# A ring of eight fetched tiles, and written-out loops, in the feed-forward stage of a graph layer

## The diff under test

The fetched tiles go through eight places (`FRING`) instead of four, so that eight fetches are issued ahead of the first send, and tile t+8 is fetched behind send t. The room comes from `fout`, the tiles of the sums, which moves from `gath` into `trow`, the float16 tiles that are free by then; `fyT` moves behind the ring. The hardware loops of TensorE, ScalarE and VectorE over the tiles are written out. The value of the tile's bin is loaded into a register ahead of the waits of its product (on VectorE it was ahead of the wait already), the barrier instruction of each product is replaced by one ahead of all tiles, and ScalarE waits for the product of tile t-2 before it copies tile t.

```diff
--- before.py
+++ after.py
@@ -26,6 +26,7 @@
 VROWS = R * NPAD
 K_BINS = 8
 FT = 28
+FRING = 8
 BINS = [-1.5, -1.0, -0.5, 0.0, 0.5, 1.0, 1.5]
 RND = 12582912.0
 YS = 512.0
@@ -152,13 +153,13 @@
         ind, scan = (gf[:, b0 + D + ECP * i:b0 + D + ECP * (i + 1)] for i in range(2, 4))
         braw = gf[0:NW, b0:b0 + D]
 
-        frow = gath[:, 0:4 * 4 * D].rearrange("p (s n) -> p s n", s=4)
-        fyT = gath[:, 8192:8192 + 2 * 2 * D].rearrange("p (s n) -> p s n", s=2)
-        fout = gath[:, 10240:10240 + 4096].bitcast(F32).rearrange("p (s n) -> p s n", s=4)
+        frow = gath[:, 0:FRING * 4 * D].rearrange("p (s n) -> p s n", s=FRING)
+        fyT = gath[:, FRING * 4 * D:(FRING + 1) * 4 * D].rearrange("p (s n) -> p s n", s=2)
         xin = gath[:, 8192:12288].bitcast(F32).rearrange("p (s n) -> p s n", s=4)
         ftmp = gath[:, 12288:16384].bitcast(F32).rearrange("p (s n) -> p s n", s=4)
 
         trow = sb("trow", [P, 4, 2 * D], F16)
+        fout = trow[:, :, :].rearrange("p s n -> p (s n)").bitcast(F32).rearrange("p (s n) -> p s n", s=4)
         wstage = sb("wstage", [P, DK, P], F32)
         bias = sb("bias", [P, 2, D], F32)
 
@@ -300,7 +301,7 @@
         f_used = sem("f_used")
         f_perm = sem("f_perm")
         f_idx = sem("f_idx")
-        f_got = [sem(f"f_got{i}") for i in range(4)]
+        f_got = [sem(f"f_got{i}") for i in range(FRING)]
         f_tr = sem("f_tr")
         f_yT = sem("f_yT")
         f_mm = sem("f_mm")
@@ -431,9 +432,9 @@
             pool.wait_ge(f_x1, 16 * NT)
 
             def fetch(t):
-                pool.indirect_dma_start(out=frow[:, t % 4, :].bitcast(I32), out_offset=None, in_=rows.ap(),
+                pool.indirect_dma_start(out=frow[:, t % FRING, :].bitcast(I32), out_offset=None, in_=rows.ap(),
                                         in_offset=bass.IndirectOffsetOnAxis(ap=fgi[:, t:t + 1], axis=0)
-                                        ).then_inc(f_got[t % 4], 16)
+                                        ).then_inc(f_got[t % FRING], 16)
 
             def send(t):
                 pool.wait_ge(f_add, t + 3)
@@ -441,12 +442,12 @@
                                         in_=fout[:, t % 4, :], in_offset=None,
                                         bounds_check=N - 1, oob_is_err=False).then_inc(f_out[t % 4], 16)
 
-            for t in range(4):
+            for t in range(FRING):
                 fetch(t)
             for t in range(FT):
                 send(t)
-                if t + 4 < FT:
-                    fetch(t + 4)
+                if t + FRING < FT:
+                    fetch(t + FRING)
             for u in range(4):
                 pool.wait_ge(f_out[u], 16 * (FT // 4))
 
@@ -595,10 +596,11 @@
                 for u in range(STEPS):
                     norm_high(i, u, True)
 
-            with act.Fori(0, FT // 4) as i:
-                for u in range(4):
-                    act.wait_ge(f_tr, 4 * i + u + 1)
-                    nc.scalar.copy(fyT[:, u % 2, :], pj[u % 2][:, :].bitcast(F16)).then_inc(f_yT, 1)
+            for t in range(FT):
+                act.wait_ge(f_tr, t + 1)
+                if t >= 2:
+                    act.wait_ge(f_mm, t - 1)
+                nc.scalar.copy(fyT[:, t % 2, :], pj[t % 2][:, :].bitcast(F16)).then_inc(f_yT, 1)
 
 
         @block.tensor
@@ -764,25 +766,24 @@
                 nc.tensor.matmul(pm[:, 0:FT], fsa[:, n % 4, :], fsc[:, n % 4, :], start=(n == 0),
                                  stop=(n == NT - 1)).then_inc(f_used, 1)
 
-            def f_transpose(m, slot, uses):
-                pe.wait_ge(f_got[slot], 16 * uses)
+            def f_transpose(m):
+                pe.wait_ge(f_got[m % FRING], 16 * (m // FRING + 1))
                 pe.wait_ge(f_yT, m + 1)
                 for c in range(2 * DK):
-                    mm = nc.tensor.transpose(pj[slot % 2][:, :].bitcast(F16)[:, c * P:(c + 1) * P],
-                                             frow[:, slot, c * P:(c + 1) * P], ident_h[:, :])
+                    mm = nc.tensor.transpose(pj[m % 2][:, :].bitcast(F16)[:, c * P:(c + 1) * P],
+                                             frow[:, m % FRING, c * P:(c + 1) * P], ident_h[:, :])
                 mm.then_inc(f_tr, 1)
 
-            def f_product(t, slot):
+            def f_product(t):
+                kb = pe.value_load(fbin[0:1, t:t + 1], min_val=0, max_val=K_BINS - 1)
                 pe.wait_ge(f_yT, t + 3)
                 pe.wait_ge(f_add, t + 1)
-                pe.nop(nofuse=True)
-                kb = pe.value_load(fbin[0:1, bass.ds(t, 1)], min_val=0, max_val=K_BINS - 1)
-                ps = ag[slot % 2][:, :]
+                ps = ag[t % 2][:, :]
                 for k in range(DK):
                     wh = wf[:, bass.ds(kb * 4096 + k * D, D)]
                     wl = wf[:, bass.ds(kb * 4096 + 2048 + k * D, D)]
-                    yh = fyT[:, slot % 2, k * P:(k + 1) * P]
-                    yl = fyT[:, slot % 2, (DK + k) * P:(DK + k + 1) * P]
+                    yh = fyT[:, t % 2, k * P:(k + 1) * P]
+                    yl = fyT[:, t % 2, (DK + k) * P:(DK + k + 1) * P]
                     nc.tensor.matmul(ps, yh, wh, start=(k == 0), stop=False)
                     nc.tensor.matmul(ps, yh, wl, start=False, stop=False)
                     mm = nc.tensor.matmul(ps, yl, wh, start=False, stop=(k == DK - 1))
@@ -790,16 +791,12 @@
 
             pe.wait_ge(wf_lo, K_BINS)
             pe.wait_ge(f_idx, 1)
-            f_transpose(0, 0, 1)
-            with pe.Fori(0, FT // 4 - 1) as i:
-                for u in range(4):
-                    f_transpose(4 * i + u + 1, (u + 1) % 4, i + 1 + (u == 3))
-                    f_product(4 * i + u, u)
-            for u in range(4):
-                t = FT - 4 + u
-                if u < 3:
-                    f_transpose(t + 1, u + 1, FT // 4)
-                f_product(t, u)
+            pe.nop(nofuse=True)
+            f_transpose(0)
+            for t in range(FT):
+                if t + 1 < FT:
+                    f_transpose(t + 1)
+                f_product(t)
 
 
         @block.vector
@@ -1301,22 +1298,20 @@
             V.tensor_tensor(fsi[:, :], fd[:, 1, :], fd[:, 0, :], ALU.add).then_inc(f_idx, 1)
 
 
-            def f_sum(i, u, reused):
-                    t = 4 * i + u
-                    kb = dve.value_load(fbin[0:1, bass.ds(t, 1)], min_val=0, max_val=K_BINS - 1)
-                    dve.wait_ge(f_mm, t + 1)
-                    if reused:
-                        dve.wait_ge(f_out[u], 16 * i)
-                    V.scalar_tensor_tensor(out=fout[:, u, :], in0=ag[u % 2][:, :],
-                                           scalar=exf[:, 7, bass.ds(kb, 1)].bitcast(F32),
-                                           in1=frow[:, u, 2 * D:4 * D].bitcast(F32), op0=ALU.mult,
-                                           op1=ALU.add).then_inc(f_add, 1)
-
-            for u in range(4):
-                f_sum(0, u, False)
-            with dve.Fori(1, FT // 4) as i:
-                for u in range(4):
-                    f_sum(i, u, True)
+            def f_sum(t):
+                kb = dve.value_load(fbin[0:1, t:t + 1], min_val=0, max_val=K_BINS - 1)
+                dve.wait_ge(f_mm, t + 1)
+                if t >= 4:
+                    dve.wait_ge(f_out[t % 4], 16 * (t // 4))
+                V.scalar_tensor_tensor(out=fout[:, t % 4, :], in0=ag[t % 2][:, :],
+                                       scalar=exf[:, 7, bass.ds(kb, 1)].bitcast(F32),
+                                       in1=frow[:, t % FRING, 2 * D:4 * D].bitcast(F32), op0=ALU.mult,
+                                       op1=ALU.add).then_inc(f_add, 1)
+
+            dve.wait_ge(f_idx, 1)
+            dve.nop(nofuse=True)
+            for t in range(FT):
+                f_sum(t)
 
 
 _INS = ['x', 'src', 'dst', 'edge_type_8', 'L0_gnn_W_self', 'L0_gnn_b_self', 'L0_gnn_W_rel', 'L0_gnn_b_rel', 'L0_ffn_W']
```

## What the kernel has to compute

```python
# x (2500, 512); 80000 edges src -> dst with a type; W_rel (16, 512, 512)
def gnn(input, heads, tails, rel):
    h_self = input @ W_self.T + b_self
    H_all = einsum('rod,nd->rno', W_rel, input) + b_rel[:, None, :]
    agg = segment_sum(H_all[rel, tails], heads) + segment_sum(H_all[rel + R, heads], tails)
    return relu(h_self + agg)

def ffn(x, W):                      # W (8, 512, 512)
    mem = sum(x[..., 0][..., None] > BINS, axis=-1)      # a bin of 0..7 for each row
    out = 0
    for k in range(8):
        out = out + (mem == k) * (x @ W[k])
    return out

x = x + gnn(layernorm(x), src, dst, edge_type_8)
x = x + ffn(layernorm(x))
```

## Baseline

| | before |
|---|---|
| time, median of 3 runs | 2567.73 us (2565.11 to 2568.12) |
| the profiled execution's own time | 2564.95 us |
| its span | 2563.1 us |
| TensorE matmul busy | 2077.2 us (81%) |
| VectorE busy | 1806.1 us (70%) |
| GpSimd busy | 1319.4 us (51%) |
| ScalarE busy | 1010.0 us (39%) |
| mean DMA rate over the span | 197 GB/s |
| first fetch of the feed-forward tiles to the end of the span | 2437.7 to 2563.1 us |

### One profiled run, no edit

One profiled execution on the slowest core, in us unless ns is written; L12 is line 12 of the kernel. 1 busy time (PEld: TensorE's weight loads), 2 busy tenths in 40 slices (PEclk: granted clock), 3 DMA queues, 4 the chain that ended last, 5 costly groups with the idle time before them and its releaser, 6 DMA issues.

```text
span 2563.1 us, 43912 instructions
## 1 busy us (share of the span) xinstructions
PE 2077.2 (81%) x9498; PEld 948.8 (37%) x9499; DVE 1806.1 (70%) x4148; ACT 1010.0 (39%) x2131; POOL 1319.4 (51%) x1336
## 2 busy tenths in 40 slices
PE   3799989999989999999999999766766666665177
PEld 2344444444444444444444444222222222222143
DVE  6567878977777777777788868767777755455911
ACT  5545656545544544544444435223133201000422
POOL 1000000006766666666777757666675777776344
PEclk9999999999999999999999999988889878688589
DMA  9333222337778777777888857566665777776654
GB/s 343 110 115 108 104 97 103 107 111 243 239 225 247 235 220 243 222 226 229 263 267 249 259 171 201 168 180 181 185 191 152 233 220 230 221 233 196 225 170 139
DMA packets 213802, 503.87 MB, mean 197 GB/s; under 512 B 29382, under 2 KB 62150, under 8 KB 213571
## 3 DMA queue, kind: packets, MB, share of 16 engines
q0 software_dynamic: 106432, 348.09, 46.4%
q10 hardware_dynamic: 86256, 113.01, 12.5%
q1 hardware_dynamic: 20882, 40.08, 4.5%
HBM read 401.57 MB, written 101.71 MB: 196 GB/s over the span
## 4 chain that ended last, share of the span: by engine, by line
PE 54%; DVE 15%; POOL 12%; issue 8%; ACT 4%; DMA 4%; DVEq 1%; ACTq 1%; SPq 0%; POOLq 0%
PE bank L685 19%; POOL gath L406 11%; PE bank L652 9%; PE bank L654 9%; PE bank L653 9%; PE bank L666 6%; DVE acc L1075 3%; ACT mov L529 2%; DVE ohc L1042 2%; DVE trow L1081 2%; DMA gath<-ffn_rows,wstage 2%; DVE ohr L1039 1%; DMA gath<-table,gidx 1%; PE bank L635 1%; DVE gath L911 1%
## 5 line engine op out<-in xcount | busy, mean ns | idle before, releaser
L406 POOL DMA_INDIRECT gath<-table,gidx x1252 | 1231.0, 983 | 1064.1 <-DMA table<-trow 536.3
L685 PE MATMUL bank<-gath,oh 128*128 x3112 | 842.9, 409 | 211.9 <-SPq L344 117.7
L1075 DVE SCALAR_TENSOR_TENSOR acc<-bank,ex,acc 128x512 f32 x778 | 583.6, 750 | 307.4 <-PE bank L685 250.3
L685 PEld LDWEIGHTS bank<-gath,oh 128*128 128x128 f16 x3112 | 317.1, 102 | 672.3 <-issue 466.8
L652 PE MATMUL bank<-big 128*128 128x512 f16 x1360 | 519.2, 382 | 24.4 <-ACT bank L508 22.5
L654 PE MATMUL bank<-big 128*128 128x512 f16 x1360 | 518.4, 381 | 0.0
L653 PE MATMUL bank<-big 128*128 128x512 f16 x1360 | 518.3, 381 | 0.0
L529 ACT ACTIVATE mov<-ohc,big 128x156 f16<-128x156 f16 (+1 forms) x626 | 214.5, 414 | 321.4 <-DVE ohc L1042 321.3
L508 ACT ACTIVATE bank<-bias,ex 128x512 f32<-128x512 f32 x340 | 234.6, 690 | 258.3 <-DVE trow L1081 215.4
L515 ACT ACTIVATE trow<-bank 128x512 f16<-128x512 f32 x320 | 189.9, 593 | 304.9 <-PE bank L654 301.4
L666 PE MATMUL bank<-mov,ohr 128*128 128x312 f16 (+1 forms) x1252 | 230.4, 312 | 93.5 <-ACT mov L529 93.3
(11 more groups left out here) (207 smaller groups left out, 1253.9 us busy)
## 6 DMA issues: line engine op xcount, KB each, us to landing
table<-trow ACTq DMA_DIRECT2D x320, 256.0 KB, 2.3
gath<-table,gidx POOLq DMA_INDIRECT x1252, 3.9
big<-in_L_gnn_W_rel SPq DMA_DIRECT2D x16, 1024.0 KB, 7.4
wstage<-in_L_gnn_W_rel ACTq DMA_DIRECT2D x60, 256.0 KB, 3.0
big<-in_L_ffn_W ACTq DMA_DIRECT2D x8, 1024.0 KB, 5.5
ffn_rows<-acc SPq DMA_DIRECT2D x20, 256.0 KB, 2.0
ffn_rows<-trow SPq DMA_DIRECT2D x20, 256.0 KB, 2.0
gath<-in_x SPq DMA_DIRECT2D x19, 256.0 KB, 3.0
```

The source lines that it names most:

```text
L406: pool.indirect_dma_start(out=gath[:, v * 2 * D:(v + 1) * 2 * D], out_offset=None, in_=table[d].ap(), in_offset=bass.IndirectOffsetOnAxis( ...
L685: mm = nc.tensor.matmul(ps, oh[:, e % HOTS, v * P:(v + 1) * P], gath[:, bass.ds(rows_at + (2 * v + h) * D, D)], start=(v == 0 and h == 0), ...
L1075: V.scalar_tensor_tensor(out=tile, in0=ag[e % 3][:, :], scalar=agg_scale, in1=tile, op0=ALU.mult, op1=ALU.add).then_inc(agg_read, 1)
```

## On the chip

New time over old: 0.9917, so faster.

| | before | after |
|---|---|---|
| median of 5 runs | 2565.11 us (2560.85 to 2568.12) | 2543.42 us (2537.78 to 2547.21) |
| ratio, 95% interval | | 0.9917 [0.9901, 0.9934] |
| span of the profiled execution | 2563.1 us | 2539.8 us |

The kernel is 21.7 us faster, a clear 0.8%. (With two more runs, the median of before moved from 2567.73 to 2565.11 us.)

The account below looks back on a forecast made before the run. With fetch latency out of the cycle, TensorE (about 3.03 us) and GpSimd (3.00 us) bound a tile, taken as 3.15 us with a DMA allowance; 2567.7 - 18 = 2550 us, range 2545 to 2561 us.

Parts of the forecast that it names:

- the round that set the pace: Feed-forward tiles: sum, send, fetch, 4.39 us DMA, transposes, 0.47 us gap, products repeat every three to four tiles; eight places remove the DMA.
- Bins loaded ahead and loops written out: TensorE's products: early bin loads should take off part of the 0.47 us issue gap; written-out code might lose at issue.
- the allowance for the DMA: Feed-forward tiles: 3.15 us a tile taken, above TensorE's 3.03 us, because 254 GB/s would be needed against about 195 GB/s.
- The load: DMA in the feed-forward tiles: each tile moves 512 KB in and 256 KB out, at 3.1 us 254 GB/s.
- The term: From the first sum to the last but one: 26 x (3.84 - 3.15) = 18 us saved.
- the baseline: Whole kernel before the change: 2567.7 us, from which the forecast subtracted 18 us; start and tail stay as they are.
- A second limit: GpSimd in the feed-forward tiles: when it waited for no sum, sends came 3.00 us apart with one fetch between.

## Review

### Why the prediction was right in its mechanism and missed the time

**The main cause: the depth of the ring takes the fetch out of the round that set the pace, and TensorE then runs without a gap.** The forecast said that the place of a fetched tile is given back by its sum, so that sum, send, fetch, landing, transposes and products form a round, and that eight places take the landing out of it. That was right. The round spans three tiles with four places, because TensorE transposes the newly fetched tile ahead of the product of the tile before it; with eight it spans seven. In the kernel before one such round takes 11.35 us from the sum of a tile to the sum three tiles on, 3.78 us a tile:

```profile
2474.72 0.75 DVE L1310 SCALAR_TENSOR_TENSOR gath<-bank,exf,gath 128x512 f32<-128x512 f32 x1 [4.28 <-PE bank L788]
...
2486.07 0.75 DVE L1310 SCALAR_TENSOR_TENSOR gath<-bank,exf,gath 128x512 f32<-128x512 f32 x1 [3.74 <-PE bank L788]
```

The mean over 26 tiles was 3.84 us. After, it is 3.036 us, exactly eight transposes and twelve matmuls. With the ring of eight alone, loops and bin loads as before, the kernel took 2541.21 us (ratio 0.992 [0.9903, 0.9936]); with the full change but only four places it took 2560.02 us (0.9992 [0.9979, 1.0005]), where before took 2561.76 us beside both. The depth of the ring is the whole measurable gain.

**Bins loaded ahead and loops written out: forecast as a small help, measured as none that counts.** They shorten an issue gap ahead of the products that shows only while fetches come late: 7.4 us in all before, 6.0 us with the new code and four places. With the ring of eight no product waits behind a late fetch, and the gap is gone, whatever the code: a tile takes 3.036 us with the bin loads put back behind the waits (2542.52 us) and with the loops and bin loads of before (2541.21 us).

**The step that failed: the allowance for the DMA.** The forecast took 3.15 us a tile instead of TensorE's 3.03 us, allowing something because 254 GB/s would be wanted where about 195 GB/s were seen. The tile measured 3.036 us: nothing had to be allowed. 195 GB/s was no limit; it was what four places asked for. In the same 61 us the rate went from 179 to 244 GB/s, the busy share of the DMA engines from 0.57 to 0.75, and TensorE never waited. The landing of a fetch became slower, 5.5 us in the median instead of 4.4 us, and the eight places hid it. The load was put too high as well: the forecast counted 768 KB a tile, but GpSimd's queue moved this much for all 28 tiles (packets, MB, share):

```profile
q0 software_dynamic: 6272, 19.81, 57.2%
```

That is 0.71 MB a tile against 0.79 MB (768 KB), so 228 GB/s and not 254 at 3.1 us a tile. The 28 fetches of 512 KB are 14.7 MB of it, and the rest, 5.1 MB, is the 2500 rows of the output at 2 KB: rows that only fill up a tile are not written.

The term was 26 x (3.84 - 3.15) = 18 us and measured 20.9 us in the profiles. This alone would not have left the range: 2567.7 - 20.9 = 2546.8 us. The other part is the baseline: before has a median of 2565.1 us in five runs, and the forecast started from 2567.7 us in three. Both together give 2544.2 us, and the runs measured 2543.4 us. A range whose lower end stood 5 us from the forecast had no room for both.

The Trainium skill, DMA: Bandwidth & Descriptors, section "Anatomy of one DMA", fits a DMA issued by GpSimd as 2.0 us plus bytes over 436 GB/s; an estimate by it for 512 KB is 3.2 us. The trace agrees roughly: 4.39 us from the start of the fetch instruction, of which the instruction itself takes 0.97 us, leaves 3.4 us. The formula counts the bytes of the one DMA alone; in the denser stream of the kernel after, the same 512 KB take 5.5 us in the median from the start.

**A second limit that was misread, at no cost to the sum.** The forecast said that GpSimd, when it waited for no sum, sent 3.00 us apart, so that it was almost as much of a limit as TensorE. It did wait for a sum: sums came 3.03 us apart, and each of these sends began 0.83 to 0.86 us behind the end of its sum. The profile still calls most of that idle time "issue"; 0.74 us of idle ahead of a send and 0.30 us ahead of a fetch are the pattern in the kernel after too. The timeline of GpSimd in the kernel with five places shows it catching up, after it had come late by 1.5 us (why it came late the profile doesn't show):

```profile
2497.98 1.02 POOL L441 DMA_INDIRECT out<-trow,wstage  x1 [2.25 <-issue]
2499.30 0.97 POOL L435 DMA_INDIRECT gath<-ffn_rows,wstage  x1 [0.30 <-issue]
2500.58 1.02 POOL L441 DMA_INDIRECT out<-trow,wstage  x1 [0.30 <-issue]
2501.90 0.97 POOL L435 DMA_INDIRECT gath<-ffn_rows,wstage  x1 [0.30 <-DVE trow L1306]
2503.18 1.02 POOL L441 DMA_INDIRECT out<-trow,wstage  x1 [0.30 <-issue]
```

A pair of send and fetch takes 2.60 us there, so GpSimd has 0.44 us to spare in a tile of 3.036 us.

**How many places are needed.** A round closes from the sum of tile t to the sum of tile t + places - 1. Its parts before are 1.59 us to the send, 1.33 us to the fetch, 4.39 us to the landing, and 4.04 us for transposes, gap and products: 11.35 us. Over three tiles that is 3.78 us, and it sets the pace; over four tiles, with five places, it would be 2.84 us, and TensorE would set it. But with the 5.3 us that a fetch takes in the denser stream it is about 12 us (the shorter gap taken off) against 4 x 3.036 = 12.1 us: no slack. That fits what five places measured, 2541.0 us with most tiles at 3.04 us, some of 3.20 to 3.47 us, and one of 3.79 us a few tiles after GpSimd came late. Six or seven places were not tried.

**The clock.** In both kernels the first tile runs at a lower granted clock, 0.54 over the stretch up to it (mostly the level of 1.2 GHz), and behind it the clock is at 2.4 GHz. Before, TensorE idled for a fetch from 2456.5 to 2458.0 us, and behind it the granted clock was 0.72 in the mean from 2458 to 2464 us, with about eight matmuls of 0.43 us instead of 0.22; tile 3 took 6.94 us. In the kernel after, TensorE did not idle again and the clock stayed at 1.00. That is part of the 20.9 us, some 1.7 us that a count of waits alone leaves out. But the idle time does not explain the dip by itself: with the full change and four places TensorE idled as long ahead of the same tile, 1.47 us, and the clock stayed at 1.00. Stretches right behind the two stalls, before and with four places (the clock is the third value from the end):

```profile
2458.00:2461.00 3.00, 2.56 (x14) 1.25 (x15) 0.00 (x0) 1.01 (x1) 1.99 (x2) 0.72 0.75 223
```

```profile
2456.00:2462.00 6.00, 5.53 (x37) 2.99 (x38) 0.75 (x1) 2.02 (x2) 2.68 (x3) 1.00 0.64 201
```

What brought the clock down in the one profile is not shown, nor how often it happens in the runs without one. Without the dip the depth of the ring is worth 17.6 us over the 26 tiles (96.5 us with four places against 78.9 us with eight, in the same code).

### What to carry to other kernels

Add up the round that gives a place back, from one release to the release that it makes possible, and divide it by the tiles that it spans, one less than the number of places here; if that is more than the busiest engine needs for a tile, the depth sets the pace, and the pace after is that engine's own sum of instructions. Don't read a DMA rate under such a round as the limit of the DMA: it is what the ring asked for. Loading registers early and unrolling can pay only where the gap stands in the chain; here they took nothing measurable off with four places, and nothing with eight, while one more place on top of them gave the whole gain.

### What the runs showed that was not expected

- Idle time that the profile calls "issue" can be a wait for another engine that had just been met: GpSimd's sends began 0.83 us behind the end of the sum, with 0.74 us of it shown as "issue"; a send that came late had only 0.30 us ahead of it.
- A bin load and a barrier instruction ahead of each product cost nothing where TensorE had no wait for a fetch: 3.036 us a tile with and without them.
- A stall of TensorE of about 1.5 us was followed by a granted clock of 0.72 in the kernel before, and by no dip (1.00) with four places in the new code.
- The fetches and sends of this stage ran at 244 GB/s with a busy share of 0.75, and a fetch of 512 KB landed in 5.5 us in the median, 1.1 us later than at 179 GB/s.
